# The loop over five bodies of the attention stage, written out on every engine

## The edit

The helper that runs the bodies no longer opens a loop for bodies 2 to 6. It calls the body ten times with a plain integer, so each engine's program holds all ten bodies one behind the other, and counts, rows and addresses that came from the loop's register are constants. SyncE, which had its own copy of the loop, calls the same helper. Nothing else differs: the same work in the same order within each engine.

```diff
-        def attention_bodies(eng, body):
-
-            for b in range(2):
-                body(Step(0, b))
-            with eng.Fori(0, B - 3) as i:
-                body(Step(i, 2))
-            for b in range(B - 1, B + 2):
+        def attention_bodies(body):
+
+            for b in range(B + 2):
                 body(Step(0, b))
...
@@ SyncE
-            for b in range(2):
-                body(Step(0, b))
-            with sp.Fori(0, B - 3) as i:
-                body(Step(i, 2))
-            for b in range(B - 1, B + 2):
-                body(Step(0, b))
+            attention_bodies(body)
...
-            attention_bodies(pe, body)
+            attention_bodies(body)
...
-            attention_bodies(act, body)
+            attention_bodies(body)
...
-            attention_bodies(dve, body)
+            attention_bodies(body)
...
-            attention_bodies(pool, body)
+            attention_bodies(body)
```

## What the kernel has to compute

```python
x = x + attn(cond(x, itok), ...)      # cond: einsum('bct,bcd->bdt', x, weights[subjects])
x = x + ffn(cond2(x, zX, zY, zR), ...)

# attn, for each sequence
xk = x + xx * time_maa_k              # and xv, xr, xg: four mixes with the row before
r = xr @ Wr.T;  k = xk @ Wk.T;  v = xv @ Wv.T
g = gelu(xg @ Wg.T)
def step(state, inp):
    rc, kc, vc = inp
    att = rc @ kc
    yc = att * Wmat @ vc + rc @ state * wb
    new_state = ws * state + kc * wk @ vc
    return (new_state, yc)
out = groupnorm(y) * ln_w + ln_b;  out = out * g @ Wo.T

# ffn: top-1 routing by softmax, relu(x W1 + b1) W2 + b2, times gate, capacity 512 rows an expert
```

## Baseline

| what | value |
|---|---|
| time, median of 3 (lowest, highest) | 1134.07 us (1133.64, 1134.82) |
| the profiled execution: its time, its span | 1134.46 us, 1132.5 us |
| mean granted TensorE clock | 0.925 |
| TensorE (PE) busy | 1004.0 us, 89% |
| VectorE (DVE) busy | 669.3 us, 59% |
| ScalarE (ACT) busy | 549.6 us, 49% |
| GpSimd (POOL) busy | 244.2 us, 22% |
| chain that ended last, by engine | PE 58%, DVE 12%, ACT 11%, issue 9%, DMA 5% |
| DMA queues of instructions | q8: 66 packets, 1.08 MB; q14: 15 packets, 0.12 MB |
| instructions in the profile | 19109 |

### One profiled run, no edit

The page is one execution under the profiler, slowest core; times in us unless marked ns, Lnnn a source line. Parts: engine busy times, 40 slices in busy tenths (PEclk is TensorE's granted clock), DMA queues, the critical chain, the costliest instruction groups (busy, mean ns, idle before and its releaser), DMA issues.

```text
span 1132.5 us, 19109 instructions
## 1 busy us (share of the span) xinstructions
PE 1004.0 (89%) x7232; PEld 759.3 (67%) x7232; DVE 669.3 (59%) x1180; ACT 549.6 (49%) x934; POOL 244.2 (22%) x166
## 2 busy tenths in 40 slices
PE   5899999999899989998999899999757269999992
PEld 2675785777577757766785677577636258877882
DVE  3764544674747656665746575757766626575541
ACT  4754834852573357436634662583252334443430
POOL 0004011210411221131112120311332503333422
PEclk9899999998999899989989898999677579999997
DMA  8029012005101400320051004101224164748642
GB/s 276 2 71 387 29 38 95 1 1 168 41 1 38 153 17 1 126 81 2 1 167 39 2 1 167 40 1 38 85 71 181 73 244 84 227 90 253 121 62 37
DMA packets 39011, 99.42 MB, mean 88 GB/s; under 512 B 5922, under 2 KB 6178, under 8 KB 34834
## 3 DMA queue, kind: packets, MB, share of 16 engines
q1 hardware_dynamic: 30066, 70.82, 18.1%
q0 software_dynamic: 8864, 27.40, 9.8%
HBM read 58.23 MB, written 35.78 MB: 83 GB/s over the span
## 4 chain that ended last, share of the span: by engine, by line
PE 58%; DVE 12%; ACT 11%; issue 9%; DMA 5%; SPq 1%; POOL 1%; ACTq 0%; DVEq 0%; POOLq 0%
PE bank L458 11%; PE bank L460 11%; PE bank L459 11%; PE bank L467 9%; PE bank L570 4%; PE bank L539 3%; PE bank L636 3%; DMA w_raw<-in_w 3%; DVE mix_lo L1142 3%; PE bank L644 2%; ACT yc L1055 2%; PE bank L622 1%; DVE att L1264 1%; ACT mix_hi L852 1%; ACT mixed_odd L842 1%
## 5 line engine op out<-in xcount | busy, mean ns | idle before, releaser
L458 PE MATMUL bank<-mix_hi,p_hi 128*128 128x512 f32 x384 | 150.1, 391 | 4.1 <-issue 2.0
L460 PE MATMUL bank<-mix_hi,p_lo 128*128 128x512 f32 x384 | 149.7, 390 | 0.0
L459 PE MATMUL bank<-mix_lo,p_hi 128*128 128x512 f32 x384 | 149.5, 389 | 0.0
L467 PE MATMUL bank<-xw 128*128 128x512 f32 x224 | 110.5, 638 | 1.4 <-DMA xw<-in_wcond 1.4
L1142 DVE TENSOR_TENSOR mix_lo<-mixed_even,mix_hi 128x512 fp32r<-128x512 f32 x64 | 64.3, 1005 | 74.1 <-ACT mix_hi L852 73.3
L1502 POOL TENSOR_TENSOR zt<-yc,zt 128x512 f32<-128x512 f32 x32 | 50.1, 1568 | 263.7 <-ACT yc L1055 263.7
L1264 DVE TENSOR_TENSOR att<-bank,decay 128x512 f32<-128x512 f32 x128 | 81.5, 684 | 37.8 <-PE bank L636 23.8
L1570 POOL DMA_INDIRECT out_rows<-res,tok_i x32 | 67.0, 2092 | 149.8 <-DVE res L1444 142.5
L458 PEld LDWEIGHTS bank<-mix_hi,p_hi 128*128 128x128 f32 x384 | 72.1, 188 | 21.3 <-issue 5.9
L460 PEld LDWEIGHTS bank<-mix_hi,p_lo 128*128 128x128 f32 x384 | 72.1, 188 | 15.2
L459 PEld LDWEIGHTS bank<-mix_lo,p_hi 128*128 128x128 f32 x384 | 72.1, 188 | 14.8
(11 more groups left out here) (170 smaller groups left out, 2250.5 us busy)
## 6 DMA issues: line engine op xcount, KB each, us to landing
w_raw<-in_w SPq DMA_DIRECT2D x16, 1024.0 KB, 13.8
slots<-du POOLq DMA_DIRECT2D x8, 1032.0 KB
rows_sb<-slots SPq DMA_DIRECT2D x8, 1032.0 KB, 5.0
xw<-in_x SPq DMA_DIRECT2D x32, 256.0 KB, 4.9
xw<-in_wcond SPq DMA_DIRECT2D x32, 256.0 KB, 5.9
x1h<-in_x SPq DMA_DIRECT2D x8, 1024.0 KB, 4.9
out_rows<-x1h SPq DMA_DIRECT2D x8, 1024.0 KB, 8.1
x1h<-x1h SPq DMA_DIRECT2D x16, 224.0 KB, 5.6
```

The lines of the kernel that those rows point to most:

```text
L458: pe.matmul(dst, lhs_hi, rhs_hi, start=start, stop=False)
L459: pe.matmul(dst, lhs_hi, rhs_lo, start=False, stop=False)
L460: return pe.matmul(dst, lhs_lo, rhs_hi, start=False, stop=stop)
L467: last = pe.matmul(dst[:], xw[:, 0, r, m * P:(m + 1) * P], xw[:, 1, r, :], start=r == 0, stop=r == KT - 1)
```

## Measured

New time over old: 0.9845, so faster.

| what | before | after |
|---|---|---|
| time, median of 6 | 1134.44 us | 1116.86 us (1116.12 to 1120.15) |
| ratio after / before, 95% interval | | 0.9845 (0.9827 to 0.9863) |
| span of the profiled execution | 1132.5 us | 1114.6 us |
| TensorE busy; mean granted clock | 1004.0 us; 0.925 | 998.4 us; 0.928 |

What follows compares the result with a forecast made beforehand. TensorE was taken to bound the kernel in the loop. About 90% of 21.7 us (12.4 stall, 9.3 mostly clock), nothing for registers, gave 1134.07 - 19.6 = about 1114.5 us, range 1109 to 1122.

Steps and rivals of the forecast that it cites:

- the stall is TensorE's own jump and ends the kernel sooner one for one: Ahead of a loop body's first matmul, TensorE idled at four jumps back, 12.4 us in all, to be won in full.
- register arithmetic brings nothing: Waits and addresses kept in registers on the engines: no gain counted, as no profile row shows them on the path.
- the clock stays at 1.00 at the head of a body once the stall has gone: First 8 us of an iteration: clock 1.00 in the first, 0.79 after the second's stall; 9.3 us of excess mostly clock.
- the dip of the clock later in every body stays as it is: Later in every iteration the clock dip was to stay, since the first iteration has it too; no gain counted.
- an excess of 21.7 us: Iterations two to five took 4.8, 5.2, 6.0 and 5.7 us more than the first: 12.4 stall, 9.3 mostly clock.
- The prediction's other case: Clock falls elsewhere in place of the start of a body, so only the 12.4 us stall is won: 1121.7 us.
- The forecast of a slower kernel: Fetching written-out code stops TensorE twice for 3.1 us per new body, with clock dips: about 1156 us; slower, chance 0.03.

## Afterwards

### Why the prediction was right

The main cause: in the looped kernel TensorE stood idle for 3.0 to 3.3 us at each of the four jumps back to the start of a body, 12.4 us in all, and its granted clock fell from 1.00 to 0.50 (from 2.4 to 1.2 GHz) behind each of these stalls, which cost another 7.9 us. Nothing covers either, as TensorE is busy in about 95% of that stretch. With the code written out on TensorE alone, and the four other engines still looping, the kernel took 1117.75 us; with all engines but TensorE written out it took 1133.48 us, beside 1133.21 us for the kernel before.

- **That the stall is TensorE's own jump and ends the kernel sooner one for one: right.** "Issue" in the waits of TensorE, with nothing to wait for, went from 12.4 us to none. With a wait for ScalarE of 13.0 us in all at the same four places of the written-out kernel the time rose to 1135.57 us, the whole gain.
- **That register arithmetic brings nothing: right.** With one-pass loops on TensorE, which keep the counts in a register and never jump back, the kernel took 1116.41 us, as the written-out one does with 1116.86 us. Taking the loops and registers from the four other engines alone changed nothing either (1133.48 us beside 1133.21 us).
- **That the clock stays at 1.00 at the head of a body once the stall has gone: right.** All heads of bodies 2 to 6 show 1.00 in the written-out kernel, and in the looped one heads 3 to 6 show 0.79, 0.79, 0.79 and 0.64 over 8 us. With the stalls put back as plain waits they fell again.
- **That the dip of the clock later in every body stays as it is: wrong, and this is the term that was mis-sized.** The prediction took about 90% of an excess of 21.7 us of the later iterations over the first, as 19.6 us (90% is 19.5), of which 12.4 us is stall and the rest, some 7 us, clock; 16.4 us were won in the stretch of the loop and 17.6 us in the whole. In the profiled executions the later dips cost 18.6 us before and 24.1 us after, so 5.5 of the 7.9 us won at the heads were given back. The first iteration was taken as the model of all, and its later dip is a short one (0.76 over 14 us); in the written-out kernel the four others had 0.63. The prediction's other case, that the clock falls elsewhere in place of the head and the time is 1121.7 us, came in part.
- **Other executions say the same of the size.** Span times what the mean clock lacks of 1.00 gives the clock's loss over the whole kernel. On one chip it averages 84.6 us over 19 executions of the looped kernel, and 80.0 us both with TensorE alone written out and with one-pass loops (4 executions each). On another chip it is 88.2 us looped (7) and 82.9 us with bodies written out and a short loop ahead of four of them (4). So some 5 us of clock came back, and not the 7.9 us of the heads; the loss of single executions of one kernel scatters by 2 to 3 us.
- **Why the later dips grew stays open.** By the same windows they cost 24.1, 24.1, 24.1 and 20.6 us in the four profiles with no stall at the heads (written out; TensorE alone written out; short loops; one-pass loops), and 18.6, 18.6 and 22.3 us in the three with stalls (looped; TensorE alone looped; waits put back). So they tend to be longer where the stalls are gone, but the two groups overlap, and bodies of one kernel differ with equal work. What sets their length was not tried.
- **The forecast of a slower kernel, by code that has to be fetched as it runs: it did not come.** The queues of instructions moved 1.10 MB after (0.90 and 0.20) and 1.20 MB before, and no stall with nothing to wait for appears in the five bodies. The looped kernel fetched code as it ran too, and more of it on queue q8: 66 packets wherever TensorE kept its loop, and 55 in every kernel where it did not, whatever the other engines did.

What makes the long jump cost 3.1 us is inferred, not shown, but three things in the traces bear on it. First, the length of the jump counts. A loop of two passes on TensorE around one wait, ahead of each of four bodies, left the time at 1118.39 us; it cost about 0.14 us at the first place and nothing at the other three. And the expert stage of both kernels has a loop on TensorE that jumps back once, over 224 matmuls where the long jump goes over some 790. That jump costs nothing that can be seen: the first matmul of its second pass (second line, after) starts 0.23 us after the last of the first pass, as the matmuls around it do.

```profile
999.16 0.39 PE L451 MATMUL bank<-w_hi,ht_lo 128*128 128x512 f32 x1
999.39 0.39 PE L449 MATMUL bank<-xt_hi,w_hi 128*128 128x512 f32 x1
```

Second, the long jumps go with more transfers of code. Queue q8 over the stretch of the five bodies (packets, MB, share), looped (204 to 735 us) and then written out (204 to 720 us):

```profile
q8 instruction: 43, 0.70, 0.6%
q8 instruction: 32, 0.52, 0.4%
```

In the 10 us around the first matmul of bodies 3 to 6 (7 us ahead of it and 3 us behind) the looped kernel moved three packets each time, and the written-out one 1, 1, 1 and 2. Over the second pass of the expert loop q8 moved none, in either kernel, so no code came in for the pass whose jump was free.

Third, in each of the four stalls of the looped kernel one of these transfers falls near the start; here is the first stall, 306.5 to 309.6 us, in the view of the DMA queues (packets, MB, share):

```profile
GB/s 0 0 211 0 0 0 0 0 0 0 0 0 0 0 0 0 0 0 0 0 0 0 0 0 0 0 0 0 0 0 0 0 0 0 0 0 0 0 0 0
...
q8 instruction: 1, 0.02, 2.2%
```

It is over within 0.3 us, so it does not fill the stall by itself, and what passes in the rest of it no row shows. The Trainium skill, page "Runtime: NRT & Kernel Launch", section "Instruction fetch mechanics", states that a taken branch to code outside the small window that the sequencer holds forces a fetch of the target before it can go on. The runs agree in both directions: 3.1 us and extra transfers for the jump over a body, nothing and no transfer for the jump over 224 matmuls. How far back a jump may go between the two before it stalls was not tried. The Trainium skill, page "Advanced Engine Details and Errata", section "Control Flow Timing", gives about 51 ns for a branch and 108 ns for a compare-and-branch. The 0.14 us seen at one place of the short loop is of that order; the three other places show less than that.

### What to carry to other kernels

Look at the first instruction of a loop's body on the busiest engine: idle time that the profile calls "issue", once per jump back and not at the entry, is the price of a long jump, and on the engine that sets the end it is won in full by writing that engine's loop out, while the other engines may keep theirs. Registers and bookkeeping of the loop were worth nothing here, and neither a jump over one wait nor one over 224 matmuls stalled, so look for the stall in the trace before writing a loop out. When a stall of TensorE goes, the clock lost behind it comes back too, but its dips elsewhere may grow, as they did here on the whole: count the stall in full and the clock only in part.

### What the runs showed of the hardware

- A jump back over a body of some 790 matmuls stopped TensorE for 3.0 to 3.3 us in the kernel before, and for 2.8 to 3.3 us where TensorE alone kept its loop; entering the same loop from the code above it cost no visible time, and neither did falling out of it into body 7 (0.99 us between the starts of the last group and the next matmul in both, as in written-out code).
- A jump back over 224 matmuls in the expert stage cost TensorE nothing visible (0.23 us from matmul to matmul across it), and no code was moved on queue q8 over the pass behind it; each jump over some 790 went with three packets on that queue within 10 us, where written-out code had one or two.
- An idle stretch of about 3 us on TensorE, from a jump or from a wait, was followed by a granted clock of 0.50 for some microseconds in 11 of the 12 places of three kernels (looped, TensorE looped alone, waits put back); the one without was behind the shortest, 2.78 us. In it matmuls of 128x512 follow each other every 0.43 us, and every 0.23 us at 1.00.
- The later dip differs from body to body in the same kernel with equal work: 0.63, 0.63, 0.63, 0.88 and 0.76 over 14 us in one execution.
